# Four neighbouring tokens to a partition, and the accumulators loaded in two halves instead of four quarters

## The chip, the core and the metric

The kernel runs on one core of one Trainium2 chip. The metric is the device time of one execution in microseconds (us), taken as the median of several runs. The five engines named below are PE (TensorE, matrix products; PEld is its weight loads), DVE (VectorE), ACT (ScalarE), POOL (GpSimd) and SP (SyncE, which here only issues transfers). A transfer is a DMA; 16 DMA engines of the core carry all of them.

## The reference

Four layers follow each other. Each makes a gated scan ("conditioner") out of the current x and a side input, routes every token to its best experts, and adds the weighted sum of the experts' outputs to x. There are N = 1024 tokens (4 sequences of 256) with D = 256 features, all in float32. The layers have 16, 8, 16 and 8 experts and take 4, 2, 2 and 2 of them for a token; the last two have a shared expert for all tokens besides. Cut to one layer:

```
def layer(x, side, cond, w, u, router, experts):            # x: (4, 256, 256)
    tf = sigmoid(cond.sum(-1))
    decay = exp(-exp(w)) * (0.5 + 0.5 * tf)
    ek = exp(min(side, 30)); ekv = ek * side
    nf, df = scan(a = a * decay + (ekv, ek))                # forward in time
    nb, db = scan(the same, backward in time)
    euk = exp(min(u + side, 30))
    r = sigmoid(x) * (nf + nb - ekv + euk * side) / max(df + db - ek + euk, 1e-8) * (0.8 + 0.2 * tf)
    gates = top_k(softmax(r @ router))                      # a few experts of each token
    y = sum(gates[:, e] * expert_e(r) for e in experts) (+ shared_expert(r))
    return x + y                                            # layer 0 adds r too
```

## The kernel before

x stays in SBUF as `x_sb`, 128 partitions by eight tiles of 256 features; a tile holds one token of each partition. Which token stands where is set by `rows_of` and `pairs_of` (L316, L320): in `(b p s)` with four blocks b and s = 2, partition p holds tokens 2p and 2p+1 of each block of 256. The same map is used by the iota `tok` (L504, the token numbers for the routing) and by the PE transposes that bring the scan's result from features-on-partitions to tokens-on-partitions (`transpose_pair`, L570), which read every second token.

A layer goes in two stages. The **routing stage** makes r, the logits, the top experts, and a map of 128-row blocks, each of one expert. The **expert stage** loops over these blocks: POOL gathers a block's rows of r from `xin_dram` (L525), PE transposes them (L718), multiplies by the expert's first weights (L737), ACT and DVE apply the function, PE transposes (L748) and multiplies by the second weights (L760), ACT scales (L1004), and POOL scatters the block into one of two DRAM accumulators with an adding DMA (L534). Blocks go alternately to `acc_dram[l][0]`, which starts as x (written by SP at L448), and `acc_dram[l][1]`, which starts as zero or as the shared expert's output (L453). A scatter waits for the one before it into the same accumulator.

At the boundary to the next layer, and at the end, SP waits for the last two scatters and loads both accumulators (`load_acc`, L410): four quarters of 256 tokens, for each quarter 256 KB into `x_sb` and 256 KB into `acc1` (in the trace `route`), with a semaphore `s_accin[h]` for each quarter. DVE adds the two (`add_up`, L330), quarter by quarter, and at a boundary each quarter then goes its way: ACT takes the sigmoid (L831), DVE multiplies it with the scan's result into r (L1041, `make_r`), PE transposes r (L593), ACT copies (L840), PE makes the logits (L601), and SP writes r to `xin_dram` (L442). DVE's order at a boundary is written out by hand:

```
add_up(ve, l, 0); make_r(l, 0)
add_up(ve, l, 1); make_r(l, 1)
add_up(ve, l, 2); add_up(ve, l, 3)
make_r(l, 2); make_r(l, 3)
```

PE has work without use in the same place, `keep_busy` (L581): matrix products into an unused bank that let TensorE's clock stay up. At a boundary PE issues 52 of them once ACT has scaled the layer's last block, then transposes quarter 0, then four more, transposes quarter 1, the logits of quarter 0, two more, and so on. At the end of the kernel each quarter is written to `out` as soon as it is added (L484).

SP's queue carries nearly all other transfers, in program order: weights of coming layers during the expert stages, the scans' inputs, r (L442), the gates (L398) and the shared expert's tiles (L453).

Of the kernel before, what the change touches and what calls it, by code (L numbers as in the profile page):

```python
# [14 lines left out]
P = 128  # L15
B, T, D, TD = 4, 256, 256, 64
N = B * T
NT = N // P
# [68 lines left out]
def build(nc, x, fsideT, cond, wkv_w, wkv_u, wl, w2tail, gate_w, norm_wc, gate_b, b1, b2, router_scale, expert_scale, expert_bias, out):  # L87
    ctx = ExitStack()
    with ctx:
# [226 lines left out]
        def rows_of(m):  # L316

            return m.rearrange("(b p s) d -> p b s d", b=B, s=2)

        def pairs_of(m):  # L320
            return m[:, :, :].rearrange("p (b s) d -> p b s d", s=2)

# [4 lines left out]
        def add_up(ve, l, h):  # L327

            ve.wait_ge(s_accin[h], 32 * l)
            ve.tensor_tensor(token_part(x_sb, h), token_part(x_sb, h), token_part(acc1, h), ALU.add).then_inc(s_xr, 1)  # L330

        @block.sync
        def _(sp):
# [61 lines left out]
            def write_gates(l):  # L395
                sp.wait_ge(s_gates, l + 1)
                for i in range(2):
                    sp.dma_start(rows_of(xin_dram[l][0:N, D:])[:, :, i, :], pairs_of(gates)[:, :, i, 0:L[l].E]).then_inc(s_gatew, 16)  # L398

# [5 lines left out]
            def load_acc(l):  # L405

                wait_scattered(sp, L[l - 1].first + L[l - 1].nb)
                for h in range(PARTS):
                    for q in range(2):
                        sp.dma_start(token_part((x_sb, acc1)[q], h), acc_dram[l - 1][q][h * N // PARTS:(h + 1) * N // PARTS, :].rearrange("(p s) d -> p s d", s=2)).then_inc(s_accin[h], 16)  # L410

# [20 lines left out]
            for l, ly in enumerate(L):  # L432
# [7 lines left out]
                for h in range(PARTS):  # L440
                    sp.wait_ge(s_xin, PARTS * l + h + 1)
                    sp.dma_start(xin_dram[l][h * N // PARTS:(h + 1) * N // PARTS, 0:D].rearrange("(p s) d -> p s d", s=2), token_part(sg if l == 0 else r_sb, h)).then_inc(s_xinw, 16)  # L442
                if l == 0:
# [7 lines left out]
                for j in range(NT * L[l].shared):  # L451
                    sp.wait_ge(s_shy, shared_base(l) + j + 1)
                    sp.dma_start(acc_dram[l][1][j // 2 * 2 * P:(j // 2 + 1) * 2 * P, :].rearrange("(p s) d -> s p d", s=2)[j % 2], yb[:, j % YRING, :]).then_inc(s_shw[j % YRING], 16)  # L453
                if l == LAYERS - 1:
# [27 lines left out]
            for h in range(PARTS):  # L482
                sp.wait_ge(s_xr, PARTS * (LAYERS - 1) + h + 1)
                sp.dma_start(out[h * N // PARTS:(h + 1) * N // PARTS, :].rearrange("(p s) d -> p s d", s=2), token_part(x_sb, h)).then_inc(s_out, 16)  # L484
            sp.wait_ge(s_out, 16 * PARTS)
# [7 lines left out]
        def _(pool):  # L493
# [9 lines left out]

            pool.iota(tok[:, :], pattern=[[2 * P, NT // 2], [1, 2]], base=-N, channel_multiplier=2, allow_small_or_imprecise_dtypes=True).then_inc(s_const, 1)  # L504
            pool.iota(spare[:, :], pattern=[[0, 1]], base=N, channel_multiplier=1, allow_small_or_imprecise_dtypes=True).then_inc(s_const, 1)
# [54 lines left out]
        def _(pe):  # L560
            pe.wait_ge(s_const, 12)

            def transpose_pair(q):
                bank = ps[2 + q.p % 2] if q.l == 0 else g_ps
                pe.wait_ge(s_g, q.n + 1)
                if q.n >= 2:
                    pe.wait_ge(s_gst, q.n - 1 if q.l == 0 else q.n)
                for i in range(2):
                    for j in range(2):
                        mm = pe.transpose(bank[:, (2 * i + j) * P:(2 * i + j + 1) * P], nd[q.l][q.p][:, 0, i, :].rearrange("p (t s) -> p s t", s=2)[:, j, :], ident[:, :])  # L570
                mm.then_inc(s_gtr, 1)
# [830 lines left out]
```

## Time and profile before

| what | value |
|---|---|
| median of three runs | 769.25 us |
| the three runs | 763.33 to 769.95 us |
| the profiled execution | 771.85 us |
| its span, first to last instruction | 770.1 us |
| mean granted TensorE clock over the span | 0.948 of full speed |
| PE busy | 644.4 us (84%) |
| DVE, ACT, POOL busy | 388.2, 314.0, 351.6 us |
| moved by DMA | 117.24 MB, 152 GB/s on average |

All rows below are of the profiled execution. A time at the start of a row is counted from the span's start, and the second number is how long the row's instructions took. A bracket at a row's end says how long the engine had been idle before and which instruction released it. "x4" counts instructions merged into the row. `SPq` is an instruction that issues a DMA: its time is that of the issue, not of the transfer. PEclk is the granted TensorE clock as a share of full speed (2.4 GHz).

### The profile page before, as it was taken

The page shows a single profiled execution, that of the slowest core. Times are in us where ns is not written, and L with a number is a line of the kernel's source. Part 1 is how long each engine was busy: PE and PEld are TensorE (multiplying, and loading weights), DVE is VectorE, ACT ScalarE, POOL GpSimd, SP SyncE. Part 2 cuts the span into 40 slices and gives each one's busy share as a digit, 9 for nine tenths or more (in the row PEclk, how much of TensorE's full clock was granted, in tenths as well). Part 3 has the DMA queues.
Part 4 walks back from the last instruction along what each step waited for, and adds up shares of the span by engine and source line. Part 5 has one row for each costly group of instructions (what it writes and reads, how often), then busy time and mean ns, then how long its engine had stood idle before and what let it go on. Part 6 is the DMA issues. An engine that isn't in the chain of part 4 may idle for free.

```text
span 770.1 us, 10987 instructions
## 1 busy us (share of the span) xinstructions
PE 644.4 (84%) x2734; PEld 395.8 (51%) x2754; DVE 388.2 (50%) x836; ACT 314.0 (41%) x795; POOL 351.6 (46%) x276
## 2 busy tenths in 40 slices
PE   0046699999999897979988797989989999999991
PEld 0035356565666463545645454545455646666660
DVE  6997477676775153767526374645143112222221
ACT  5676255545554232444525344535243222222220
POOL 2000658787875304567712257777305004444332
PEclk9998899999999959999999999989989999999996
DMA  7997736666665626897563746776693002233226
GB/s 238 431 334 263 235 72 145 136 150 133 134 120 104 151 97 164 229 261 211 79 172 100 235 104 147 195 195 130 133 406 114 28 13 42 43 46 52 35 24 189
DMA packets 65929, 117.24 MB, mean 152 GB/s; under 512 B 13248, under 2 KB 43424, under 8 KB 64720
## 3 DMA queue, kind: packets, MB, share of 16 engines
q1 hardware_dynamic: 42064, 83.18, 31.9%
q0 software_dynamic: 23808, 33.35, 25.3%
q8 instruction: 29, 0.48, 0.3%
q14 instruction: 28, 0.23, 0.1%
HBM read 80.63 MB, written 35.87 MB: 151 GB/s over the span
## 4 chain that ended last, share of the span: by engine, by line
PE 54%; DMA 15%; DVE 13%; issue 7%; POOL 6%; ACT 3%; SPq 1%; ACTq 0%; POOLq 0%; DVEq 0%
PE ps L737 23%; PE ps L760 11%; DMA acc_dram<-yb,idx_map 6%; DMA xg<-xin_dram,idx_map 6%; PE ps L618 5%; POOL acc_dram L534 4%; PE ps L635 3%; PE ps L718 3%; PE ps L748 3%; DMA route<-acc_dram 2%; POOL xg L525 2%; DVE arena L1041 2%; PE ps L601 2%; PE ps L581 1%; DVE arena L1070 1%
## 5 line engine op out<-in xcount | busy, mean ns | idle before, releaser
L534 POOL DMA_INDIRECT acc_dram<-yb,idx_map x124 | 204.3, 1647 | 204.8 <-ACT yb L1004 163.5
L737 PE MATMUL ps<-arena,tT 128*128 x588 | 266.6, 584 | 3.9 <-ACT tT L962 2.0
L525 POOL DMA_INDIRECT xg<-xin_dram,idx_map x124 | 132.6, 1070 | 64.7 <-issue 34.7
L760 PE MATMUL ps<-arena,aT 128*128 (+1 forms) x588 | 155.3, 389 | 0.0
L737 PEld LDWEIGHTS ps<-arena,tT 128*128 128x128 f32 x588 | 109.1, 197 | 81.7 <-issue 73.3
L760 PEld LDWEIGHTS ps<-arena,aT 128*128 128x128 f32 (+1 forms) x588 | 100.9, 193 | 19.4 <-issue 11.2
L976 ACT ACTIVATE s<-ps 128x256 f32<-128x256 f32 (+2 forms) x124 | 50.3, 406 | 144.0 <-PE ps L737 144.0
L1041 DVE TENSOR_TENSOR act<-s,ps 128x176 f32<-128x176 f32 (+2 forms) x85 | 40.0, 470 | 119.0 <-ACT s L976 75.4
L1004 ACT ACTIVATE yb<-ps,xg 128x256 f32<-128x256 f32 x124 | 58.8, 474 | 98.9 <-PE ps L760 96.3
L718 PE MATMUL ps<-ident,xg 128*128 128x128 f32 x248 | 51.0, 289 | 35.7 <-DMA xg<-xin_dram,idx_map 20.9
L748 PEld LDWEIGHTS ps<-ident,act 128*128 128x128 f32 (+1 forms) x294 | 39.1, 139 | 56.8 <-issue 52.1
L1335 DVE COPY aT<-ps 128x512 f32<-128x512 f32 x23 | 15.9, 692 | 93.9 <-PE ps L748 93.9
L718 PEld LDWEIGHTS ps<-ident,xg 128*128 128x128 f32 x248 | 31.6, 145 | 60.9 <-issue 28.2
L581 PE MATMUL ps<-bias_hi,ones 128*128 128x512 bf16 x208 | 52.2, 405 | 3.1 <-ACT yb L1004 2.5
L748 PE MATMUL ps<-ident,act 128*128 128x128 f32 (+1 forms) x294 | 53.6, 277 | 0.0
L1323 DVE TENSOR_SCALAR act<-ps 128x256 f32<-128x256 f32 x47 | 20.0, 425 | 51.4 <-ACT s L976 51.3
L618 PE MATMUL ps<-arena,route 128*128 128x512 f32 (+1 forms) x96 | 43.0, 588 | 1.5 <-ACT act L918 1.5
L570 PE MATMUL ps<-ident,arena 128*128 128x128 f32 x16 | 4.1, 403 | 46.8 <-DVE arena L1096 46.8
L962 ACT ACTIVATE tT<-ps 128x256 f32<-128x256 f32 x77 | 28.9, 375 | 34.3 <-PE ps L718 34.1
L330 DVE TENSOR_TENSOR x_sb<-x_sb,route 128x512 f32<-128x512 f32 x16 | 11.0, 691 | 61.6 <-DMA route<-acc_dram 61.4
L1089 DVE RECIPROCAL route<-route 128x256 f32<-128x256 f32 x24 | 41.9, 1746 | 0.1
L1041 DVE TENSOR_TENSOR route<-route 128x512 f32<-128x512 f32 (+1 forms) x48 | 38.5, 822 | 5.5 <-ACT route L831 4.8
(170 smaller groups left out, 714.3 us busy)
## 6 DMA issues: line engine op xcount, KB each, us to landing
arena<-in_w SPq DMA_DIRECT2D x18, 768.0 KB, 5.7
arena<-in_w SPq DMA_DIRECT2D x4, 3072.0 KB, 22.1
arena<-in_w SPq DMA_DIRECT2D x17, 480.0 KB
route<-exp_dram SPq DMA_DIRECT2D x24, 256.0 KB, 4.3
arena<-in_w SPq DMA_DIRECT2D x1, 6144.0 KB, 20.6
exp_dram<-arena SPq DMA_DIRECT2D x4, 1024.0 KB, 5.0
xin_dram<-route SPq DMA_DIRECT2D x16, 256.0 KB, 4.4
acc_dram<-x_sb SPq DMA_DIRECT2D x4, 1024.0 KB, 5.0
```

What stands on the lines that cost most here:

```text
L525: pool.indirect_dma_start(out=xg[:, q, 0:ly.row], out_offset=None, in_=xin_dram[l], in_offset=bass.IndirectOffsetOnAxis(ap=idx_map[:, r:r ...
L534: pool.indirect_dma_start(out=acc_dram[l][q], out_offset=bass.IndirectOffsetOnAxis(ap=idx_map[:, r:r + 1].bitcast(U32), axis=0), in_=yb[:, ...
L581: pe.matmul(y_ps[1][:, 0:512], ones[:, :], bias_hi[:, 0:512], start=True, stop=True)
L618: mm = pe.matmul(to[:, 0:w], xT_tile(c, j), W[l][:, E, w1_at(c) + o:w1_at(c) + o + w], start=(c == 0), stop=(c == C - 1))
L718: mm = pe.transpose(tT_ps[:, c * P:(c + 1) * P], xg[:, g % RING, c * P:(c + 1) * P], ident[:, :])
L737: mm = pe.matmul(to[:, 0:w], tT[:, g % 2, c, :], W[l][:, bass.ds(e, 1), w1_at(c) + o:w1_at(c) + o + w].rearrange("p o n -> p (o n)"), star ...
L748: mm = pe.transpose(aT_ps[0:w, j * P:(j + 1) * P], act[:, g % 2, o:o + w], ident[:, :])
L760: mm = pe.matmul(y_ps[g % 2][:, 0:D], aT[0:w, g % 2, j, :], W[l][0:w, bass.ds(e, 1), w2_at(j):w2_at(j) + D].rearrange("p o n -> p (o n)"), ...
L976: sc.activation(s1[:, at:at + H], h_ps[h_bank(l, g)[0]][:, 0:H], [ACT.Sigmoid, ACT.Gelu, ACT.Silu, ACT.Silu][l], scale=(1.702 if l == 0 el ...
L1004: sc.activation(yb[:, g % YRING, :], y_ps[g % 2][:, 0:D], ACT.Copy, scale=xg[:, g % RING, bass.ds(e + D, 1)]).then_inc(s_y, 1)
L1041: return ve.tensor_tensor(o, a, b, op)
L1089: mark = tick(ve.reciprocal(n_d[:, 1, k - 6, :], n_d[:, 1, k - 6, :]))
```

## The change

The token map becomes two halves b with s = 4: partition p holds tokens 4p to 4p+3 of each half of 512 tokens. So rows of a partition that lie next to each other in DRAM make pieces of 4 KB where they were 2 KB. `load_acc` loads halves: four transfers of 512 KB instead of eight of 256 KB, with one semaphore for each half, and `add_up` of quarters 0 and 1 waits for the first half, of 2 and 3 for the second. All other places follow the map; r and the output are still written quarter by quarter. PE's and POOL's instructions, their order and the keep-busy counts stay.

```diff
         def rows_of(m):
-            return m.rearrange("(b p s) d -> p b s d", b=B, s=2)
+            return m.rearrange("(b p s) d -> p b s d", b=2, s=4)
         def pairs_of(m):
-            return m[:, :, :].rearrange("p (b s) d -> p b s d", s=2)
+            return m[:, :, :].rearrange("p (b s) d -> p b s d", s=4)
+        def half_of(m, b):
+            return m[b * N // 2:(b + 1) * N // 2, :].rearrange("(p s) d -> p s d", s=4)
+        def part_rows(m, h):
+            return half_of(m, h // 2)[:, h % 2 * 2:h % 2 * 2 + 2, :]
...
         def add_up(ve, l, h):
-            ve.wait_ge(s_accin[h], 32 * l)
+            ve.wait_ge(s_accin[h // 2], 32 * l)
...
             def load_acc(l):
                 wait_scattered(sp, L[l - 1].first + L[l - 1].nb)
-                for h in range(PARTS):
+                for h in range(2):
                     for q in range(2):
-                        sp.dma_start(token_part((x_sb, acc1)[q], h), acc_dram[l - 1][q][h * N // PARTS:(h + 1) * N // PARTS, :].rearrange("(p s) d -> p s d", s=2)).then_inc(s_accin[h], 16)
+                        sp.dma_start((x_sb, acc1)[q][:, 4 * h:4 * h + 4, :], half_of(acc_dram[l - 1][q], h)).then_inc(s_accin[h], 16)
...
-                    sp.dma_start(rows_of(xin_dram[l][0:N, D:])[:, :, i, :], pairs_of(gates)[:, :, i, 0:L[l].E]).then_inc(s_gatew, 16)
+                    sp.dma_start(rows_of(xin_dram[l][0:N, D:])[:, i, :, :], pairs_of(gates)[:, i, :, 0:L[l].E]).then_inc(s_gatew, 16)
...
-                    sp.dma_start(xin_dram[l][h * N // PARTS:(h + 1) * N // PARTS, 0:D].rearrange("(p s) d -> p s d", s=2), token_part(sg if l == 0 else r_sb, h)).then_inc(s_xinw, 16)
+                    sp.dma_start(part_rows(xin_dram[l][:, 0:D], h), token_part(sg if l == 0 else r_sb, h)).then_inc(s_xinw, 16)
...
-                    sp.dma_start(acc_dram[l][1][j // 2 * 2 * P:(j // 2 + 1) * 2 * P, :].rearrange("(p s) d -> s p d", s=2)[j % 2], yb[:, j % YRING, :]).then_inc(s_shw[j % YRING], 16)
+                    sp.dma_start(half_of(acc_dram[l][1], j // 4)[:, j % 4, :], yb[:, j % YRING, :]).then_inc(s_shw[j % YRING], 16)
...
-                sp.dma_start(out[h * N // PARTS:(h + 1) * N // PARTS, :].rearrange("(p s) d -> p s d", s=2), token_part(x_sb, h)).then_inc(s_out, 16)
+                sp.dma_start(part_rows(out, h), token_part(x_sb, h)).then_inc(s_out, 16)
...
-            pool.iota(tok[:, :], pattern=[[2 * P, NT // 2], [1, 2]], base=-N, channel_multiplier=2, allow_small_or_imprecise_dtypes=True).then_inc(s_const, 1)
+            pool.iota(tok[:, :], pattern=[[4 * P, NT // 4], [1, 4]], base=-N, channel_multiplier=4, allow_small_or_imprecise_dtypes=True).then_inc(s_const, 1)
...
-                for i in range(2):
-                    for j in range(2):
-                        mm = pe.transpose(bank[:, (2 * i + j) * P:(2 * i + j + 1) * P], nd[q.l][q.p][:, 0, i, :].rearrange("p (t s) -> p s t", s=2)[:, j, :], ident[:, :])
+                g = nd[q.l][q.p][:, 0, :, :].rearrange("p b t -> p (b t)").rearrange("p (t s) -> p s t", s=4)
+                for j in range(4):
+                    mm = pe.transpose(bank[:, j * P:(j + 1) * P], g[:, j, :], ident[:, :])
```

On SP, at the boundary between the second and the third layer, the queue held these rows before. `acc_dram1_0` and `acc_dram1_1` are the second layer's two accumulators; the last row is the third layer's r.

```order
L425 DMA arena<-in_w2 128x960 [waits block_transposed] x5
L410 DMA x_sb<-acc_dram1_0 128x512 [waits scattered1,scattered0,g_staged]
L410 DMA route<-acc_dram1_1 128x512
L410 DMA x_sb<-acc_dram1_0 128x512
L410 DMA route<-acc_dram1_1 128x512
L410 DMA x_sb<-acc_dram1_0 128x512
L410 DMA route<-acc_dram1_1 128x512
L410 DMA x_sb<-acc_dram1_0 128x512
L410 DMA route<-acc_dram1_1 128x512
L442 DMA xin_dram2<-route 256x1x256 [waits xin_ready] x4
```

And now, in the same place:

```order
L431 DMA arena<-in_w2 128x960 [waits block_transposed] x5
L416 DMA x_sb<-acc_dram1_0 128x1024 [waits scattered1,scattered0,g_staged]
L416 DMA route<-acc_dram1_1 128x1024
L416 DMA x_sb<-acc_dram1_0 128x1024
L416 DMA route<-acc_dram1_1 128x1024
L448 DMA xin_dram2<-route 128x2x256 [waits xin_ready] x4
```

Four loads of 1024 elements a partition stand where eight of 512 stood; nothing else is moved past them, and the first row still waits for the same scatters.

On DVE, at the same boundary, this stood before (`acc_loaded0` to `acc_loaded3` are the quarters' semaphores `s_accin`):

```order
L330 TENSOR_TENSOR x_sb<-x_sb,route 128x512 [waits acc_loaded0,g_staged]
L1041 TENSOR_TENSOR route<-route 128x512 [waits sigmoid_made]
L330 TENSOR_TENSOR x_sb<-x_sb,route 128x512 [waits acc_loaded1]
L1041 TENSOR_TENSOR route<-route 128x512 [waits sigmoid_made]
L330 TENSOR_TENSOR x_sb<-x_sb,route 128x512 [waits acc_loaded2]
L330 TENSOR_TENSOR x_sb<-x_sb,route 128x512 [waits acc_loaded3]
L1041 TENSOR_TENSOR route<-route 128x512 [waits sigmoid_made] x2
L1205 COPY xg<-ps 128x128 [waits logits_done]
```

And now (line 330 has become 336, line 1041 is 1047):

```order
L336 TENSOR_TENSOR x_sb<-x_sb,route 128x512 [waits acc_loaded0,g_staged]
L1047 TENSOR_TENSOR route<-route 128x512 [waits sigmoid_made]
L336 TENSOR_TENSOR x_sb<-x_sb,route 128x512 [waits acc_loaded0]
L1047 TENSOR_TENSOR route<-route 128x512 [waits sigmoid_made]
L336 TENSOR_TENSOR x_sb<-x_sb,route 128x512 [waits acc_loaded1] x2
L1047 TENSOR_TENSOR route<-route 128x512 [waits sigmoid_made] x2
L1211 COPY xg<-ps 128x128 [waits logits_done]
```

The instructions and their order are the same; the first add now waits for a semaphore that counts the whole first half, and the second add waits for the same one.

## Rows read from the trace of the kernel before

**Rows 1.** The chain that ended last, shares of the span by line.

```profile
PE ps L737 23%; PE ps L760 11%; DMA acc_dram<-yb,idx_map 6%; DMA xg<-xin_dram,idx_map 6%; PE ps L618 5%; POOL acc_dram L534 4%; PE ps L635 3%; PE ps L718 3%; PE ps L748 3%; DMA route<-acc_dram 2%; POOL xg L525 2%; DVE arena L1041 2%; PE ps L601 2%; PE ps L581 1%; DVE arena L1070 1%
```

**Rows 2.** Line L330 (DVE's adds): idle time before it, us and times.

```profile
  DMA route<-acc_dram: 61.4, 10
```

**Rows 3.** Timeline of the second boundary: start us, us, engine, line, operation.

```profile
391.60 0.33 SPq L410 DMA_DIRECT2D x_sb<-acc_dram  x1
...
395.29 0.69 DVE L330 TENSOR_TENSOR x_sb<-x_sb,route 128x512 f32<-128x512 f32 x1 [15.04 <-DMA route<-acc_dram]
...
397.51 0.63 PE L593 MATMUL ps<-ident,route 128*128 128x128 f32 x4 [1.07 <-DVE route L1041]
...
398.11 0.69 DVE L330 TENSOR_TENSOR x_sb<-x_sb,route 128x512 f32<-128x512 f32 x1 [0.74 <-DMA route<-acc_dram]
...
400.24 0.66 PE L593 MATMUL ps<-ident,route 128*128 128x128 f32 x4 [1.24 <-DVE route L1041]
...
404.01 1.92 PE L601 MATMUL ps<-gw,route 128*128 128x16 f32 x16
```

**Rows 4.** Timeline of the first boundary.

```profile
260.94 0.33 SPq L410 DMA_DIRECT2D x_sb<-acc_dram  x1
...
264.43 0.69 DVE L330 TENSOR_TENSOR x_sb<-x_sb,route 128x512 f32<-128x512 f32 x1 [15.01 <-DMA route<-acc_dram]
...
266.65 0.63 PE L593 MATMUL ps<-ident,route 128*128 128x128 f32 x4 [2.08 <-DVE route L1041]
...
268.77 1.12 PE L593 MATMUL ps<-ident,route 128*128 128x128 f32 x4
...
275.36 3.42 PE L601 MATMUL ps<-gw,route 128*128 128x8 f32 x16
```

**Rows 5.** Timeline of the third boundary.

```profile
551.34 0.33 SPq L410 DMA_DIRECT2D x_sb<-acc_dram  x1
...
554.71 0.69 DVE L330 TENSOR_TENSOR x_sb<-x_sb,route 128x512 f32<-128x512 f32 x1 [15.10 <-DMA route<-acc_dram]
...
556.93 0.63 PE L593 MATMUL ps<-ident,route 128*128 128x128 f32 x4 [0.58 <-DVE route L1041]
...
557.19 0.69 DVE L330 TENSOR_TENSOR x_sb<-x_sb,route 128x512 f32<-128x512 f32 x1 [0.40 <-DMA route<-acc_dram]
...
559.32 0.66 PE L593 MATMUL ps<-ident,route 128*128 128x128 f32 x4 [0.90 <-DVE route L1041]
...
563.35 2.69 PE L601 MATMUL ps<-gw,route 128*128 128x8 f32 x16
```

**Rows 6.** Timeline of the kernel's end.

```profile
758.14 0.32 SPq L410 DMA_DIRECT2D x_sb<-acc_dram  x1
...
764.36 0.69 DVE L330 TENSOR_TENSOR x_sb<-x_sb,route 128x512 f32<-128x512 f32 x1 [2.27 <-DMA route<-acc_dram]
...
766.96 0.69 DVE L330 TENSOR_TENSOR x_sb<-x_sb,route 128x512 f32<-128x512 f32 x1 [0.58 <-DMA route<-acc_dram]
```

**Rows 7.** Half a microsecond of the second boundary; the last number is GB/s.

```profile
398.00:398.50 0.50, 0.50 (x5) 0.26 (x3) 0.39 (x1) 0.00 (x0) 0.00 (x0) 1.00 1.04 402
```

**Rows 8.** Weight loads by shape: busy us, mean ns, idle before.

```profile
L718 PEld LDWEIGHTS ps<-ident,xg 128*128 128x128 f32 x248 | 31.6, 145 | 60.9 <-issue 28.2 <-DMA xg<-xin_dram,idx_map 24.6 <-ACT yb L936 1.8
...
L570 PEld LDWEIGHTS ps<-ident,route 128*128 128x128 f32 x48 | 7.2, 204 | 2.1 <-issue 1.3 <-DVE route L1096 0.4
```

**Rows 9.** Waits of the first boundary's routing stage: us, times, longest.

```profile
POOL xg L525 <- DVE idx_map L1280: 9.8, 1, 9.8
```

**Rows 10.** Stretches of 1 us: length, PE, PEld, DVE, ACT, POOL busy; PEclk, DMA, GB/s.

```profile
267.00:268.00 1.00, 0.78 (x5) 0.51 (x5) 0.33 (x1) 0.64 (x2) 0.00 (x0) 0.66 1.03 397
...
341.00:342.00 1.00, 0.00 (x0) 0.00 (x0) 0.77 (x2) 0.20 (x1) 0.00 (x0) 1.00 1.16 307
342.00:343.00 1.00, 0.20 (x1) 0.20 (x2) 0.00 (x0) 0.52 (x1) 0.78 (x1) 0.70 1.07 378
...
404.00:405.00 1.00, 1.00 (x12) 1.00 (x10) 0.00 (x0) 0.77 (x2) 0.00 (x0) 1.00 0.77 248
```

## The prediction

> **What bounds the kernel now.** I read the chain that ended last first: over half of it is PE in the expert stages, which the change does not touch, and the accumulators' way back is 2% of it [rows 1]. Small as that is, nothing else runs then: DVE sat 61.4 us in all before its adds, at ten of sixteen of them until a load from the accumulators landed [rows 2]. So the four places of those loads decide, and I read their timelines next: three boundaries between layers and the end.
>
> At the second boundary [rows 3] the first load is issued at 391.60, and the first quarter's add starts at 395.29, 3.7 us later. The sigmoid and the product follow, and PE transposes quarter 0 at 397.51. The second add again waits for its load and starts at 398.11, 6.5 us after the first issue; 2.1 us later PE transposes quarter 1 (400.24), and the last logits end at 404.01 + 1.92 = 405.93. At the first boundary [rows 4] the first add comes 3.5 us after the first issue, and from there DVE and ACT set the pace: the second transposes start at 268.77, 4.34 us after the first add. At the third [rows 5] the adds come 3.4 and 5.9 us after the first issue, the second transposes 8.0. At the end [rows 6] the second add comes 6.2 us and the last 8.8 us after it. What matters for the change: quarter 0's round (add, sigmoid, product, transposes) is done while quarter 1 is still on its way.
>
> The profiled execution took 771.85 us around a span of 770.1. The median of the runs is 769.25, 2.6 below it; I sum in the profile's time and take 2.6 off at the end.
>
> **The change part by part.**
>
> *The first add waits for 1 MB instead of 512 KB.* The transfers go in the same order, so the first half is what quarters 0 and 1 are now. When does it land? At the latest when the second quarter does now: 6.5, 5.9 and 6.2 us after the first issue [rows 3, 5, 6], 6.2 on average. At the earliest when the first quarter does now plus 512 KB at the best rate that a stretch of these loads shows, 402 GB/s [rows 7]: 524,288 bytes / 402 GB/s = 1.3 us, so 3.5 + 1.3 = 4.8 (4.8, 5.0 and 4.7 at the three boundaries). I take the middle, 5.5: the bytes are the same, but half as many transfers have to be completed on the way.
>
> From there quarter 0's round has no cover, and the pace is DVE's and ACT's: second transposes 4.34 us after the first add [rows 4], so 5.5 + 4.34 = 9.84 us after the first issue. Now they come 7.83 (first), 8.64 (second) and 7.98 us (third) after it [rows 3 to 5]. The change costs 2.0 + 1.2 + 1.9 = 5.1 us. With 4.8 it costs 1.3 + 0.5 + 1.2 = 3.0, with 6.2 it costs 2.7 + 1.9 + 2.6 = 7.2. Behind the second transposes PE, ACT and DVE go on as now, so the shift stays. On DVE the add of quarter 0 has r's product, the other adds and the routing queued behind it; ACT's sigmoids and PE's transposes and logits wait for those.
>
> *The end.* The second half ends with the eighth quarter-load now, 8.8 us after the first issue [rows 6]; at best it is 4.8 + 2.6 (1 MB at 402 GB/s) = 7.4, as no output is written beside it. Then two adds instead of one stand before the last write, 0.69 us more. With 8.1 that is -0.7 + 0.7 = 0; bounds -0.7 and +0.7.
>
> *TensorE's clock.* PE's useless products at a boundary end at about the time of the first add, and they don't move: they start when the last block is scaled. PE was idle before the first transposes for 2.08, 1.07 and 0.58 us [rows 3 to 5]. The first add moves by 2.0, 1.8 and 2.1 us (5.5 less 3.5, 3.7 and 3.4), which makes these gaps 4.1, 2.9 and 2.7 us. After the gap of 2.08 us the granted clock fell: it is 0.66 on average from 267 to 268, so it went from 2.4 to 1.2 GHz in that stretch; in an expert stage it fell likewise after PE had stood idle past 341 to 342 [rows 10]. After the 1.07 us at the second boundary it was still 1.00 at 404. So I expect the fall at the second and third boundary too. Its price is the way from the first transposes to the end of the logits: 278.78 - 266.65 = 12.1 us at the first boundary, mostly at 1.2 GHz; 405.93 - 397.51 = 8.4 at the second; 566.04 - 556.93 = 9.1 at the third [rows 3 to 5]. That adds 3.7 + 3.0 = 6.7 us. It is 0 if the clock holds; more than 6.7 if the shared expert's products behind the logits also begin at 1.2 GHz.
>
> *Transposes of the scan's result.* Their weight loads read every fourth element instead of every second. The row has 204 ns a load at a step of two, and 145 ns for contiguous loads [rows 8]: 59 ns more. If doubling the step costs that again, 48 loads cost 2.8 us; at least 0, since such loads lie beside PE's products. I take 0, as a stall of weight loads between two transposes would first have to outlast the product that covers it. The Trainium skill (SBUF — State Buffer, section on the port swizzle) says that SBUF is read in 16-byte lines and that full rate wants two hits in a line, which a step of four floats no longer gives. By that rule the 2.8 us would be paid; the row at a step of two, where the rule still sees two hits, has a slower load all the same, so the trace doesn't bear out that line as the border.
>
> *Everything else at nothing.* x comes once, in larger pieces, while the scans fill DVE. r, the gates and the shared tiles are written in as many pieces as before, at other addresses. Their cover is the routing: the gathers that need r and the gates were waiting for the map, not for these writes [rows 9]. Were the gates' writes later than the map, each microsecond would come back in four layers. SP's four saved issues free it earlier, for writes that wait for r anyway. The experts' blocks hold the same number of tokens in another order.
>
> **Sum.** 5.1 + 0 + 6.7 = 11.8 us: 783.6 in the profile's time, 781 against the median.
>
> **The rivals.**
>
> *The clock holds.* Then only the path's 5.1 us are paid: 769.25 + 5.1 = 774.4. For it: two gaps of over a microsecond at the second boundary (1.07 and 1.24 us [rows 3]) went by at full clock. Against it: both new gaps are longer than the 2.08 us that ended in a fall, and even with the first half at its earliest they would be 2.2 and 2.0 us (1.07 + 1.1 and 0.58 + 1.4).
>
> *The pieces set the loads' time, not the bytes* (the case that isn't slower). If a piece of 4 KB takes no longer than one of 2 KB, the first half lands when quarter 0 does now. The second add then needs no wait: second transposes at 3.5, 3.7 and 3.4 + 4.34 us, a change of 0, -0.6 and -0.3. At the end the second half lands at 6.2 instead of 8.8, and one more add stands behind it: -2.6 + 0.7 = -1.9. Together -2.8, and the gaps stay: 769.25 - 2.8 = 766.4. It decides once the first half lands within 3.7 us. For it: the second quarter takes 2.4 to 2.8 us after the first where 402 GB/s would need 1.3, so something other than bytes costs time there. Against it: 402 GB/s is reached with 2 KB pieces. The Trainium skill (DMA: Bandwidth & Descriptors, rules for kernel authors) asks to merge small transfers into larger ones, up to 1 MiB and more; by its fit of about 2 us a transfer plus bytes at 436 GB/s, an estimate from that page, 1 MiB would take 4.4 us. The rows have 3.5 us for the first 512 KB, so they lie close to that.
>
> *The program does something else than it says.* Its order shows four loads of 1024 elements a partition, so I give this nothing.
>
> **How the numbers follow.** A measurement of this kernel can tell about 1% from no change (its three runs lie 0.9% apart): 7.7 us, so 761.6 and 776.9. The forecast, with the clock falling at one or both more boundaries, is 777 to 787 and has 0.53. The clock holds at about 774, with 0.27. The loads get faster, about 766, with 0.14. The last 0.06 is for that together with a clock that stays up at the first boundary as well: 766.4 - 3.7 is 763, near the quickest run shown, and a little more luck makes it faster by over 1%. So faster 0.06, same 0.27 + 0.14 = 0.41, slower 0.53. The range's upper end takes the path at 7.2, the end at 0.7, the clock at 6.7 and the transposes at 2.8: 769.25 + 17.4 = 787. Its lower end reaches to the rival of the pieces, 766. The forecast's own range is 777 to 787.
>
> **What would show it.** In the changed kernel's timeline the first add should come about 5.5 us after the first load's issue, the second add right behind quarter 0's product with no wait for a load, and PE idle 2.7 to 4.1 us before the first transposes of each boundary. The granted clock should be 0.5 over the logits of the second and third boundary. The step on the landing is wrong if the first add comes before 4.8 or after 6.2; the step on the clock is wrong if it stays at 1.00 there. The forecast is wrong as a whole if the second transposes come no later than 8.5 us after the first issue at all three boundaries.

## The result and the profile after

The changed kernel took 775.08 us (median of 20 runs, 765.12 to 784.18) against 768.19 for the kernel before (20 runs): 1.0083, 95% interval 1.0044 to 1.0123. The ratios here and below leave out the executions that took over 1.5% longer than the fastest of their kernel; over all executions the means are 774.3 and 768.3 us, 1.0079. Beside later experiments the changed kernel measured 1.0185 (1.0131 to 1.0240) on a second chip and 1.0101 (1.0043 to 1.0159) on a third. The forecast was 781.0, or 1.5%, with a range of 777 to 787: the direction came, on the first chip with a little over half of the size, and the time lies below the range. The profiled execution took 774.05 us around a span of 772.3, 2.2 more than the one of before.

The second boundary in the timeline of the changed kernel, to be laid beside [rows 3] (start us, us, engine, line, operation, idle time before it and what ended that):

```profile
397.42 0.33 SPq L416 DMA_DIRECT2D x_sb<-acc_dram  x1
...
402.36 0.69 DVE L336 TENSOR_TENSOR x_sb<-x_sb,route 128x512 f32<-128x512 f32 x1 [16.22 <-DMA route<-acc_dram]
404.36 0.68 DVE L336 TENSOR_TENSOR x_sb<-x_sb,route 128x512 f32<-128x512 f32 x1
...
404.59 0.63 PE L599 MATMUL ps<-ident,route 128*128 128x128 f32 x4 [2.27 <-DVE route L1047]
...
406.49 0.66 PE L599 MATMUL ps<-ident,route 128*128 128x128 f32 x4 [0.41 <-DVE route L1047]
...
410.25 1.92 PE L607 MATMUL ps<-gw,route 128*128 128x16 f32 x16
```

The first add starts 4.94 us after the first issue (3.69 before), and the second no longer waits for a load. The second transposes come 9.07 us after the issue (8.64 before) and the logits end 14.75 after it (14.33 before). So of the 1.25 us by which the first add is later, 0.4 are left at the end of the logits.

The first boundary, beside [rows 4]:

```profile
261.50 0.33 SPq L416 DMA_DIRECT2D x_sb<-acc_dram  x1
...
266.47 0.69 DVE L336 TENSOR_TENSOR x_sb<-x_sb,route 128x512 f32<-128x512 f32 x1 [16.70 <-DMA route<-acc_dram]
...
268.69 1.09 PE L599 MATMUL ps<-ident,route 128*128 128x128 f32 x4 [3.77 <-DVE route L1047]
269.57 1.91 PE L587 MATMUL ps<-bias_hi,ones 128*128 128x512 bf16 x4
271.28 1.06 PE L599 MATMUL ps<-ident,route 128*128 128x128 f32 x4
```

The third, beside [rows 5], and the two waits at the end, beside [rows 6]:

```profile
555.48 0.33 SPq L416 DMA_DIRECT2D x_sb<-acc_dram  x1
...
560.43 0.69 DVE L336 TENSOR_TENSOR x_sb<-x_sb,route 128x512 f32<-128x512 f32 x1 [16.48 <-DMA route<-acc_dram]
...
562.65 0.63 PE L599 MATMUL ps<-ident,route 128*128 128x128 f32 x4 [1.97 <-DVE route L1047]
...
564.55 0.65 PE L599 MATMUL ps<-ident,route 128*128 128x128 f32 x4 [0.41 <-DVE route L1047]
...
760.16 0.32 SPq L416 DMA_DIRECT2D x_sb<-acc_dram  x1
...
764.95 1.29 DVE L336 TENSOR_TENSOR x_sb<-x_sb,route 128x512 f32<-128x512 f32 x2 [13.25 <-DMA route<-acc_dram]
768.48 1.29 DVE L336 TENSOR_TENSOR x_sb<-x_sb,route 128x512 f32<-128x512 f32 x2 [2.24 <-DMA route<-acc_dram]
```

All four first adds stand 4.8 to 5.0 us behind the first issue. At the end the last pair starts 8.3 us after it, where the last single add came at 8.8 [rows 6]. DVE's wait for the loads, to be compared with [rows 2], is in fewer pieces and 3.5 us longer in all:

```profile
  DMA route<-acc_dram: 64.9, 5
```

Stretches of the changed kernel: two of half a microsecond within loads (last number GB/s), then four of 1 us with the granted clock (third number from the end):

```profile
264.00:264.50 0.50, 0.50 (x4) 0.20 (x2) 0.00 (x0) 0.00 (x0) 0.00 (x0) 1.00 1.01 410
400.00:400.50 0.50, 0.50 (x4) 0.26 (x3) 0.00 (x0) 0.00 (x0) 0.00 (x0) 1.00 1.06 426
...
267.00:268.00 1.00, 0.00 (x0) 0.00 (x0) 0.30 (x2) 0.63 (x1) 0.00 (x0) 0.84 0.99 406
270.00:271.00 1.00, 1.00 (x4) 0.44 (x3) 1.00 (x2) 1.00 (x4) 0.00 (x0) 0.50 0.26 85
...
409.00:410.00 1.00, 1.00 (x12) 1.00 (x11) 0.43 (x1) 0.60 (x1) 0.00 (x0) 1.00 0.68 228
...
566.00:567.00 1.00, 0.91 (x7) 0.46 (x5) 0.69 (x2) 0.77 (x2) 0.00 (x0) 1.00 0.45 197
```

In the kernel before, the middle of the second boundary's loads ran slower:

```profile
394.50:395.00 0.50, 0.50 (x4) 0.22 (x3) 0.00 (x0) 0.00 (x0) 0.00 (x0) 1.00 0.97 246
395.50:396.00 0.50, 0.50 (x3) 0.21 (x3) 0.48 (x1) 0.00 (x0) 0.00 (x0) 1.00 0.73 254
```

The clock fell at the first boundary, as before, but in this execution it stayed at 2.4 GHz over the logits of the second and third. The weight loads that read every fourth element take what those of every second did [rows 8] (first row: contiguous loads; second: every fourth):

```profile
L724 PEld LDWEIGHTS ps<-ident,xg 128*128 128x128 f32 x248 | 32.3, 147 | 58.6 <-issue 29.7 <-DMA xg<-xin_dram,idx_map 20.8 <-ACT yb L942 1.8
L576 PEld LDWEIGHTS ps<-ident,route 128*128 128x128 f32 x48 | 7.2, 206 | 2.5 <-issue 1.3 <-DVE route L1102 0.9
```

### The profile page after: what moved, and what is told of

Its sections match the earlier page's. It is cut to its first block, busy times and chain, and to the rows that moved or that the text cites. A ratio compares the mean times of both kernels' runs of the same rounds, so it can differ in the third digit from the quotient of the medians.

```text
span 772.3 us, 10991 instructions
## 1 busy us (share of the span) xinstructions
PE 649.1 (84%) x2754; PEld 397.1 (51%) x2754; DVE 387.6 (50%) x836; ACT 314.1 (41%) x795; POOL 349.0 (45%) x276
## 4 chain that ended last, share of the span: by engine, by line
PE 39%; DMA 10%; issue 5%; POOL 4%; DVE 2%; ACT 2%; SPq 0%; DVEq 0%; ACTq 0%; POOLq 0%
PE ps L743 17%; PE ps L766 8%; PE ps L624 5%; DMA xg<-xin_dram,idx_map 4%; DMA acc_dram<-yb,idx_map 3%; POOL acc_dram L540 3%; PE ps L641 3%; PE ps L724 2%; DMA route<-acc_dram 2%; PE ps L754 2%; POOL xg L531 1%; DVE route L1047 1%; PE ps L607 1%; PE ps L633 1%; DVE x_sb L336 1%
## 5 line engine op out<-in xcount | busy, mean ns | idle before, releaser
L743 PE MATMUL ps<-arena,tT 128*128 x588 | 269.6, 589 | 2.0 <-ACT tT L968 2.0
L531 POOL DMA_INDIRECT xg<-xin_dram,idx_map x124 | 131.0, 1056 | 65.3 <-issue 35.7
L624 PE MATMUL ps<-arena,route 128*128 128x512 f32 (+1 forms) x96 | 40.4, 559 | 1.5 <-ACT act L924 1.5
```

Of the source, the lines that this page charges most:

```text
L531: pool.indirect_dma_start(out=xg[:, q, 0:ly.row], out_offset=None, in_=xin_dram[l], in_offset=bass.IndirectOffsetOnAxis(ap=idx_map[:, r:r ...
L624: mm = pe.matmul(to[:, 0:w], xT_tile(c, j), W[l][:, E, w1_at(c) + o:w1_at(c) + o + w], start=(c == 0), stop=(c == C - 1))
L743: mm = pe.matmul(to[:, 0:w], tT[:, g % 2, c, :], W[l][:, bass.ds(e, 1), w1_at(c) + o:w1_at(c) + o + w].rearrange("p o n -> p (o n)"), star ...
```

## The experiments

Each table has the ratio to the kernel before on the same chip with its 95% interval, and the mean granted clock over all executions of the experiment and of the kernel before. Each group of runs stands on one chip of its own. Over the 11 to 23 executions of the kernel before there, a straight line through time against mean clock gives 6.0, 4.8, 4.6, 4.8 and 7.7 us for 0.010 of clock, in the order of the groups. This is a correlation; e8 below tests whether the clock is a cause. "Filling" is `keep_busy`, "map" the new one with four neighbouring tokens a partition.

Theory A is the prediction's: the first add comes late, TensorE idles longer and its clock falls more often, and the rest costs nothing. Theory B is its rival: the new map costs time by itself. Later runs split both.

### The late add, the map, and more filling

| run | edit | ratio | clock (before) |
|---|---|---|---|
| e1_late_wait | kernel before; adds of quarters 0 and 1 wait for both | 1.0109 (1.0061 to 1.0157) | 0.9445 (0.9497) |
| e2_map_quarters | map alone, eight quarter loads of 2 KB pieces | 1.0072 (1.0036 to 1.0108) | 0.9488 |
| e3_after_warm | changed kernel, filling 67, 60, 60 | 1.0154 (1.0115 to 1.0193) | 0.9511 |
| e4_two_quarters_one_half | map; first half in two quarters, second in one | 1.0174 (1.0126 to 1.0222) | 0.9385 |

```diff
@@ e1, against the kernel before @@
-ve.wait_ge(s_accin[h], 32 * l)
+for k in range(h // 2 * 2, h // 2 * 2 + 2):
+    ve.wait_ge(s_accin[k], 32 * l)
@@ e2, against the changed kernel @@
-ve.wait_ge(s_accin[h // 2], 32 * l)
+ve.wait_ge(s_accin[h], 32 * l)
-for h in range(2):
+for h in range(PARTS):
-        sp.dma_start((x_sb, acc1)[q][:, 4 * h:4 * h + 4, :], half_of(acc_dram[l - 1][q], h)).then_inc(s_accin[h], 16)
+        sp.dma_start(token_part((x_sb, acc1)[q], h), part_rows(acc_dram[l - 1][q], h)).then_inc(s_accin[h], 16)
@@ e3, against the changed kernel @@
-keep_busy(52)
+keep_busy({1: 67, 2: 60, 3: 60}[l])
@@ e4, against e2: the quarter loads for h in range(2), then @@
-ve.wait_ge(s_accin[h], 32 * l)
+ve.wait_ge(s_accin[min(h, 2)], 32 * l)
+for q in range(2):
+    sp.dma_start((x_sb, acc1)[q][:, 4:8, :], half_of(acc_dram[l - 1][q], 1)).then_inc(s_accin[2], 16)
```

> The kernel before with one thing changed: the adds of quarters 0 and 1 wait for both of their loads, those of 2 and 3 for both of theirs; map, pieces of 2 KB and eight loads stay. Theory A (the late first add costs the time, and the longer idle time of PE makes its clock fall more often): the first add comes 5.8 to 6.5 us after the first issue, the second transposes about 10 to 10.8 us after it, +2 to +3 us at each of three boundaries, 5 to 10 us slower than before, ratio 1.007 to 1.013. Theory B (the new token map costs the time, by its addresses or its transposes): within 2 us of before, ratio 0.997 to 1.003.

> The changed kernel with the accumulators loaded in quarters again: eight loads in pieces of 2 KB, one semaphore a quarter; the map of four neighbouring tokens stays. Theory A: the first add again 3.3 to 3.8 us after the first issue, time as before, ratio 0.997 to 1.003. Theory B: as slow as the changed kernel, ratio 1.005 to 1.012.

> The changed kernel with more useless products on PE ahead of the first transposes: 67, 60 and 60 at the three boundaries instead of 52. If TensorE's clock has a part in the loss: the idle time before the first transposes goes under 1 us, the clock stays at 2.4 GHz through the logits of the first boundary too, which saves about 3.7 us there and less at the others, 3 to 5 us faster than the changed kernel, ratio to before 1.001 to 1.005. If only the late add costs time: the same as the changed kernel, ratio 1.006 to 1.011.

> The map of four neighbours, the first half loaded in two quarters (pieces of 2 KB, a semaphore each), the second half in one load for each accumulator (pieces of 4 KB). Theory A: the first add comes as early as before, 3.3 to 3.8 us after the first issue, and the second half earlier than its last quarter did; 0 to 2 us faster than before, ratio 0.996 to 1.001. Theory B: as slow as the changed kernel, ratio 1.005 to 1.012.

The late add alone costs 1.1%: theory A's side. But the map alone costs too, where A had nothing; e4, which gives back the early first add, was slower still; and with more filling the clock was up and the time too. Of the 11.0 us by which e4's executions are longer in the mean, its lower clock is worth 6.7 by this chip's line; why the clock is that low there is not shown. Neither theory held whole, and it had to be known first how far two such ratios can stray.

### The same again, and the half loads without the map

| run | edit | ratio | clock (before) |
|---|---|---|---|
| n1_before_again | none | 1.0032 (0.9999 to 1.0065) | 0.9518 (0.9492) |
| e2b_map_again | as e2 | 1.0103 (1.0042 to 1.0163) | 0.9480 |
| e7_halves_2kb | old map, half loads in 2 KB pieces | 1.0192 (1.0137 to 1.0247) | 0.9418 |
| n2_after_again | the changed kernel | 1.0185 (1.0131 to 1.0240) | 0.9387 |

```diff
@@ e7, against the kernel before @@
-ve.wait_ge(s_accin[h], 32 * l)
+ve.wait_ge(s_accin[h // 2], 32 * l)
-for h in range(PARTS):
+for h in range(2):
-        sp.dma_start(token_part((x_sb, acc1)[q], h), acc_dram[l - 1][q][h * N // PARTS:(h + 1) * N // PARTS, :].rearrange("(p s) d -> p s d", s=2)).then_inc(s_accin[h], 16)
+        sp.dma_start((x_sb, acc1)[q][:, 4 * h:4 * h + 4, :].rearrange("p (b s) d -> p b s d", s=2), acc_dram[l - 1][q][h * N // 2:(h + 1) * N // 2, :].rearrange("(b p s) d -> p b s d", b=2, s=2)).then_inc(s_accin[h], 16)
```

> The kernel before, unchanged, against itself. Theory A (the half's late landing costs 3 to 8 us, the token map by itself nothing; the 1.0072 of the map alone was the spread of executions) needs a ratio here that can stray by about half a per cent: 0.995 to 1.005. Theory B (the token map costs 3 to 5 us by itself) needs a tight one: 0.998 to 1.002, so that 1.0072 cannot be chance. Outside 0.995 to 1.005, no ratio of these runs under 0.7% can be read.

> The new token map with eight quarter loads, a second time. Theory A: 0.997 to 1.004. Theory B: 1.004 to 1.011 again.

> The old token map with four loads of 512 KB in 2 KB pieces, and adds that wait for a half. The first add starts 5.4 to 6.3 us after the first issue, as where two quarters were waited for (5.38 to 6.26), against 4.95 with 4 KB pieces. Theory A: 1.008 to 1.014, above the changed kernel on the same chip by 0.2 to 0.6% because the pieces load slower. Theory B: level with the changed kernel, within 0.2%, because what the slower pieces cost the old map saves.

> The changed kernel again, beside the map alone and the half loads alone on the same chip. Theory A: 1.006 to 1.011, above the map alone by 0.4% or more. Theory B: within 0.3% of the map alone.

A kernel against itself strays by 0.3%, so the cost of the map (1.0072, 1.0103) is real, and so is that of half loads on the old map (1.0192). Whether the second comes on top of the first is not settled: the changed kernel, which has both, lies 0.8% above the map alone, with intervals that overlap. With 2 KB pieces the first add came 5.0 to 5.4 us after the first issue at the boundaries. That kernel and the changed one are level; what the larger pieces may gain and what the new rows may cost are not parted by this. The clock is lower in both late kernels. In this profile of the changed kernel it fell at the second boundary, as had been forecast for every one:

```profile
395.47 0.33 SPq L416 DMA_DIRECT2D x_sb<-acc_dram  x1
...
400.46 0.69 DVE L336 TENSOR_TENSOR x_sb<-x_sb,route 128x512 f32<-128x512 f32 x1 [18.04 <-DMA route<-acc_dram]
...
402.69 1.08 PE L599 MATMUL ps<-ident,route 128*128 128x128 f32 x4 [4.10 <-DVE route L1047]
...
401.00:402.00 1.00, 0.00 (x0) 0.00 (x0) 0.30 (x2) 0.63 (x1) 0.00 (x0) 0.56 1.00 406
406.00:407.00 1.00, 1.00 (x7) 1.00 (x6) 0.52 (x1) 0.63 (x2) 0.00 (x0) 0.50 0.22 74
```

The filling ends earlier against the first issue here than in the first profile (the last scatter but one waited 2.38 us for an earlier one to land, against 0.59), so PE idles 4.10 us instead of 2.27. The logits end 19.76 us after the first issue, against 14.75 in the first profile: the fall cost 5.0 us here. The same program thus has either kind of boundary.

### The idle time of TensorE by itself

| run | edit | ratio | clock (before) |
|---|---|---|---|
| e8_before_cold | kernel before, filling 43, 43, 42 | 1.0088 (1.0045 to 1.0131) | 0.9393 (0.9515) |
| e5_before_warm | kernel before, filling 60, 56, 54 | 0.9999 (0.9960 to 1.0038) | 0.9508 |
| e3b_after_warm_look | as e3, one profile | 778.02 us, one run | 0.950 |

```diff
@@ e8 @@
-keep_busy(52)
+keep_busy({1: 43, 2: 43, 3: 42}[l])
@@ e5 @@
-keep_busy(52)
+keep_busy({1: 60, 2: 56, 3: 54}[l])
```

> The kernel before with fewer filling products ahead of each boundary (43, 43 and 42 in place of 52), so that TensorE idles about 4.0, 3.0 and 2.7 us before the first transposes, as in the changed kernel, with the loads and adds of before. Theory A (the longer idle time is what lowers the clock in more executions): the mean clock over the executions falls by 0.003 to 0.010 against before, ratio 1.003 to 1.009. Rival R (the idle time ahead of the first transposes does not decide it): clock within 0.003 of before, ratio 0.997 to 1.003.

> The kernel before with more filling products (60, 56 and 54), which leave TensorE idle for about 0.4, 0.3 and 0.6 us before the first transposes. Theory A: mean clock up by 0.002 to 0.005, ratio 0.994 to 0.999. Rival R: clock within 0.003, ratio 0.997 to 1.003. Above 1.004, with a clock no lower, the filling products cost something by themselves, as the run of the changed kernel with more of them (1.0154 at a mean clock of 0.951) would have it.

> The changed kernel with 67, 60 and 60 filling products, one more profile: six of its eight executions took 777 to 780 us at a clock like that of the two that took 770 to 772. If the filling products ran at half clock at a boundary there, they last some 28 us in place of 14, and that boundary is about 13 us longer. Otherwise they last 13 to 15 us at each boundary and the time sits in the stages of the experts.

e8 takes out only useless work: loads, adds and rows are those of before. The mean of its executions is 7.3 us longer at a clock lower by 0.0122, and by this chip's line that clock alone is worth 5.7. Its second boundary (timeline, then two stretches of 1 us):

```profile
389.47 0.69 DVE L330 TENSOR_TENSOR x_sb<-x_sb,route 128x512 f32<-128x512 f32 x1 [16.82 <-DMA route<-acc_dram]
...
391.69 1.09 PE L593 MATMUL ps<-ident,route 128*128 128x128 f32 x4 [4.77 <-DVE route L1041]
...
387.00:388.00 1.00, 0.00 (x0) 0.00 (x0) 0.00 (x0) 0.00 (x0) 0.00 (x0) 1.00 0.72 262
392.00:393.00 1.00, 1.00 (x5) 0.66 (x4) 0.30 (x2) 0.81 (x2) 0.00 (x0) 0.50 1.05 403
```

PE stands idle 4.77 us, and its transposes (0.63 us for four before, 1.09 here) run at 1.2 GHz. So idle time ahead of the first transposes does lower the clock and does cost microseconds; here theory A's rival falls. Closing the gaps of the kernel before (e5) gains nothing, and its mean clock is no higher; in its profile the clock fell during the first boundary's logits although PE had idled only 0.35, 0.70 and 0.47 us before the first three transposes. In the second profile of the changed kernel with more filling, that filling took 13.1 to 14.6 us at each boundary, so it never ran at half clock; most of the difference to the first profile (776.2 us against 768.6) lies in the second layer's expert stage. That stage, counted here and below from the start of the map's last instruction to the next first load, took 105.6 us against 99.2.

### The map in two halves, and more filling again

A row number in `xin_dram` and the accumulators is only a label inside the kernel. So the map splits: tokens on partitions (load of x, transposes of step four, output), and the rows' layout in DRAM (r, gates, shared tiles, accumulators, `tok`).

| run | edit | ratio | clock (before) |
|---|---|---|---|
| e14_tokens_only | new tokens, old rows, quarter loads | 1.0008 (0.9969 to 1.0046) | 0.9516 (0.9521) |
| e15_rows_only | old tokens, new rows, quarter loads | 1.0125 (1.0056 to 1.0195) | 0.9452 |
| e17_after_gap | changed kernel, filling 60, 58, 57 | 1.0100 (1.0043 to 1.0158) | 0.9510 |
| n3_after_same_chip | the changed kernel | 1.0101 (1.0043 to 1.0159) | 0.9478 |

```diff
@@ e14, against the kernel before (with the new transposes of step four and output) @@
-sp.dma_start(pairs_of(x_sb), rows_of(x)).then_inc(s_x, 16)
+sp.dma_start(x_sb[:, :, :].rearrange("p (b s) d -> p b s d", s=4), x.rearrange("(b p s) d -> p b s d", b=2, s=4)).then_inc(s_x, 16)
@@ e15, against e2 (with the old transposes and output) @@
-sp.dma_start(pairs_of(x_sb), rows_of(x)).then_inc(s_x, 16)
+sp.dma_start(x_sb[:, :, :].rearrange("p (b s) d -> p b s d", s=2), x.rearrange("(b p s) d -> p b s d", b=B, s=2)).then_inc(s_x, 16)
@@ e17, against the changed kernel @@
-keep_busy(52)
+keep_busy({1: 60, 2: 58, 3: 57}[l])
```

> The new assignment of tokens to partitions in the load of x, the transposes of step four and the output, with the rows of xin, gates and accumulators in DRAM laid out as before (a row number is only a label inside the kernel), eight quarter loads. Theory G (the layout of the rows, pieces of 1 and 2 KB at a distance of 4 KB, is what makes the map alone slower, because the first quarter lands later): 0.997 to 1.003, first adds 3.4 to 3.6 us after the first issue. Theory O (the order of the tokens costs it, by the transposes or by which rows a block gathers): 1.004 to 1.010. Theory N (neither; the 1.0072 and 1.0103 were mostly spread of clock): 0.997 to 1.004 here and below.

> The other half: tokens stay on the partitions as before, the rows in DRAM are laid out four to a partition as in the changed kernel, eight quarter loads. Theory G: 1.004 to 1.010, first adds 3.5 to 4.1 us. Theory O: 0.997 to 1.003. Theory N: 0.997 to 1.004.

> The changed kernel with 60, 58 and 57 filling products, so that TensorE idles 2.1, 1.0 and 0.9 us before the first transposes, about as in the kernel before. Theory A (that idle time lowers the clock): mean clock within 0.003 of before's on this chip, and what is left is the later landing and what the map costs, ratio 1.003 to 1.008. Rival R (the clock falls for another reason in the changed kernel): the clock and the ratio stay where the changed kernel's are on this chip.

> The changed kernel beside the three others. Theory A: clock 0.004 to 0.011 below before, ratio 1.008 to 1.019, and above the one with more filling products by 0.3% or more. Rival R: level with that one within 0.2%.

The rows' layout is what the map costs; which tokens a partition holds, and the transposes, cost nothing measurable. A small part of it can be seen at the end, where the same eight quarter loads run beside nothing but the output. First load and last add of e14 (old rows):

```profile
755.88 0.32 SPq L416 DMA_DIRECT2D x_sb<-acc_dram  x1
...
764.90 0.69 DVE L336 TENSOR_TENSOR x_sb<-x_sb,route 128x512 f32<-128x512 f32 x1 [0.73 <-DMA route<-acc_dram]
```

and of e15 (new rows, pieces of 2 KB that start 4 KB apart):

```profile
759.62 0.32 SPq L416 DMA_DIRECT2D x_sb<-acc_dram  x1
...
769.25 0.69 DVE L336 TENSOR_TENSOR x_sb<-x_sb,route 128x512 f32<-128x512 f32 x1 [0.64 <-DMA route<-acc_dram]
```

The last add comes 9.02 us after the first issue in the one and 9.63 in the other. Five profiles with old rows have 8.82 to 9.23, three with new rows 9.59 to 9.82. So 0.6 us are seen here, of several.

The rest is not found in the expert stages. The second layer's took 98.8 to 106.5 us in nine profiles with old rows, mean 100.9, and 99.2 to 105.6 in ten with new ones, mean 102.2 (those of the next section included), but at the same clock no difference is left: where the stage's mean clock was 0.966 or 0.967, two with old rows took 100.8 and 101.4, five with new ones 99.2 to 103.3, mean 101.4. The other three stages show none either: 184.3 and 184.6 us, 132.9 and 132.2, 173.8 and 173.9.

The extra filling did bring the clock back (0.9510 against 0.9478), but not the time: theory A's condition came, its ratio did not.

### Half loads on the old rows, with more filling

| run | edit | ratio | clock (before) |
|---|---|---|---|
| e18_halves_gap | as e7, filling 60, 58, 57 | 1.0103 (1.0041 to 1.0165) | 0.9475 (0.9525) |
| e7b_halves_2kb_again | as e7 | 1.0134 (1.0074 to 1.0194) | 0.9433 |

> Rows in DRAM and tokens as in the kernel before, four loads of 512 KB in 2 KB pieces, and 60, 58 and 57 filling products so that TensorE idles no longer before the first transposes than in the kernel before. Only the later landing is left. Theory S (three separate costs: landing 2 to 4 us, clock, rows): clock within 0.003 of before, ratio 1.002 to 1.006. Rival T (with the first add late, the boundary costs the same whether the clock holds or not, as the changed kernel with more filling products showed at 1.0100): 1.008 to 1.015.

> The same without the extra filling products, beside it. Theory S: clock 0.005 to 0.012 below before, ratio 1.009 to 1.019. Rival T: level with the one with more filling products within 0.3%.

The ratio of e18 lies in the range of rival T and above that of theory S, but S's condition, a clock within 0.003 of before, did not come: it is 0.0050 lower. So this decides little. In the profile of e18, the longest of its six executions (791.5 us), the 2 KB pieces landed late (first adds 5.1 to 6.1 us after the first issue), PE idled 2.5 to 3.1 us at each boundary in spite of the filling, and the clock fell at all three.

## Why the prediction missed

Both terms of the sum were too high, so 775.08 lies below 777: the path (5.1 us, of which about 2.5 came) and the clock (6.7 us for falls at both further boundaries, neither of which the first profile has). A third cost, the new rows, stood at nothing. Step by step:

**The first half's landing** was put at 5.5 us after the first issue and measured 4.8 to 5.0: the lower bound was right. Over the loads of the second boundary the 4 KB pieces ran at 379 GB/s on average (399.0 to 404.0 us), the 2 KB pieces before at 322 (393.5 to 399.5), with 246 to 279 in their middle; where 2 KB pieces came in as few transfers (e7, e7b, e18), the first add came after 5.0 to 6.1 us. So the middle between the bounds was the wrong choice, and the rival of the pieces had half a point, though at 1.3 to 1.6 us later than quarter 0 the half decided against it. The estimate of 4.4 us that I drew from the Trainium skill (DMA: Bandwidth & Descriptors, Anatomy of one DMA — SWDGE (gpsimd) path) was for one transfer of 1 MiB, by a fit to transfers that GpSimd issues; here two of 512 KB, issued by SP, were in after 4.9.

**Second transposes** were to follow 4.34 us after the first add, a figure from a boundary that was partly at 1.2 GHz. At full clock they follow after 4.13 and 4.12. The shift is 0.4 and 1.1 us at the second and third boundary instead of 1.2 and 1.9, and 1.95 instead of 2.0 at the first. Carried to the finished map it is 0.4 at the second (28.55 to 28.96 us after the first issue) and 1.0 at the third (29.1 to 30.0 in three profiles with old rows and eight quarter loads, 30.6 to 30.7 in four with half loads, all at full clock). At the first, where the clock is low, profiles with equal time at 1.2 GHz give 0.7 to 1.5. About 2.5 us in all, where 5.1 were forecast.

**The end** at nothing: 11.96 us from first issue to the last instruction before, 12.14 after. Right.

**The clock** is the step that failed. That longer gaps lower it is shown by e8, at 7.3 us for gaps somewhat longer than those forecast (4.4, 4.8 and 2.8 us). But from the fall after 2.08 us [rows 4] the prediction expected a fall at both further boundaries, and held against its rival that even the earliest landing would leave gaps of 2.2 and 2.0. Such gaps came (2.27 and 1.97 us in the first profile), and the clock stayed at 1.00 over the logits of both, which the prediction had named as the sign that this step is wrong. In the two other profiles of the changed kernel it fell at the second boundary alone, after 4.10 and 2.73 us, and held at the third after 2.17 and 2.40. Where it fell it cost more than the 3.7 us forecast: the second boundary's logits ended 5.0 and 4.3 us later than in the first profile. Over executions the mean clock is 0.0105 below before's on the second chip and 0.0043 on the third, worth 5.0 and 2.1 us by their lines, against 6.7 forecast; on the first chip before's mean clock is not known.

**Transposes** at nothing: 206 ns a weight load against 204, and e14 level with before. Right. But the 59 ns between 204 and 145 [rows 8] cannot be put down to the step of two, as contiguous loads of another line took 197 ns in the kernel before:

```profile
L737 PEld LDWEIGHTS ps<-arena,tT 128*128 128x128 f32 x588 | 109.1, 197 | 81.7 <-issue 73.3
```

The Trainium skill (SBUF — State Buffer, section on the port swizzle) wants two hits in a 16-byte line for full rate. Steps of four floats, with one hit, cost the same here as steps of two.

**Everything else at nothing** missed in the other direction. I counted the pieces of r, gates and shared tiles, found as many as before "at other addresses", and looked for what hides their writes. The addresses were a cost: rows laid four to a partition measured 1.0125, or with the new tokens as well 1.0072 and 1.0103. That such pieces load later is shown at the end of the kernel, for 0.6 us; there the changed kernel escapes by loading whole 4 KB pieces, but writes and gathers keep the new rows. Where the rest of that cost sits is not shown.

So three costs stand where two were forecast: a smaller landing, a clock that falls in some executions, and the rows, which were missing. They do not simply add. Each kernel's mean over all executions less that of before, with the clock's share taken off by the chip's line, leaves 2.9, 6.1 and 3.4 us for the rows (e2, e2b, e15), 8.4 and 4.0 for half loads on the old rows (e7, e7b), 6.8 and 2.9 for the changed kernel, which has both, on the second and third chip, and 2.0 for the kernel before against itself. The path's 2.5 us and the rows' 3 to 6 would make 5 to 9: one of the two chips fits and the other falls short, and half loads on the old rows cost more than their path. That the time came out within 6 us of the forecast on the first chip is in part luck, as the missing cost made up for part of what was sized too high. On the second chip, where the clock fell most, the sum came to more than the forecast. How the costs combine stays open, and so does why more filling brings back the clock of the changed kernel and not its time.

## What to carry to other kernels

A larger transfer delays its first byte's consumer: when half loads replace quarter loads, count the lost overlap against the gain in rate, here 1.3 to 1.6 us later for the first add against 379 GB/s instead of 322. A layout that leaves the number and size of pieces alone can still cost, so vary layout and grouping in separate kernels before believing either is free, and do not expect their costs to add. Idle time of TensorE ahead of a serial stretch can cost by its clock (7.3 us in e8); test that by taking useless work away, which changes nothing else. And one fall after one gap is no rule for the next: here longer gaps went by at full clock.

## What the runs showed of the hardware

- Pieces of 2 KB that start 4 KB apart loaded later than the same pieces end to end at the kernel's end: add of the last of four quarters 9.59 to 9.82 us after the first issue against 8.82 to 9.23.
- Idle time alone does not tell whether the clock falls: PE kept 2.4 GHz after 2.27 us in one execution and lost it after 2.08 us in the kernel before. The Trainium skill (TensorE: Matmul & The Clock Gate, part 1) says that activity is judged on a schedule that runs free of the program, so that the point where the clock changes varies from run to run; the two kinds of boundary above agree with it.
- The same program's mean clock differed between two chips, over six executions on each: 0.9387 and 0.9478 for the changed kernel, at 1.0185 and 1.0101. The kernel before had 0.9492 and 0.9521 there.
- A program against itself gave 1.0032 (0.9999 to 1.0065) at 12 and 17 executions.
